# Clamping of the second gate moved from VectorE to GpSimd, and one low part of the down weights moved in VectorE's order

**Profiler page.** The page is one execution under the profiler, slowest core; times in us unless marked ns, Lnnn a source line. Parts: engine busy times, 40 slices in busy tenths (PEclk is TensorE's granted clock), DMA queues, the critical chain, the costliest instruction groups (busy, mean ns, idle before and its releaser), DMA issues.

```text
span 155.9 us, 3369 instructions; the slowest of 8 cores (154.8 to 155.9 us)
## 1 busy us (share of the span) xinstructions
PE 150.0 (96%) x979; PEld 138.8 (89%) x979; DVE 105.0 (67%) x230; ACT 98.3 (63%) x174; POOL 64.0 (41%) x50
## 2 busy tenths in 40 slices
PE   6899999999999999999999999999999999999983
PEld 6798988898998989988898998899999999999983
DVE  0346546972067620576269847799999999999963
ACT  3536565479376595866596265976888886856220
POOL 2112093399999599999999100000000000000400
PEclk9999999999999999999999999999999999999999
DMA  3999999999996000499995008999999200000001
GB/s 50 202 303 319 326 336 318 341 315 328 325 367 229 11 0 0 128 335 296 296 321 211 0 6 196 296 306 323 342 323 367 83 0 0 0 4 0 0 2 38
DMA packets 8338, 29.78 MB, mean 191 GB/s; under 512 B 1024, under 2 KB 1664, under 8 KB 7808
## 3 DMA queue, kind: packets, MB, share of 16 engines
q1 hardware_dynamic: 8032, 29.30, 58.8%
q10 hardware_dynamic: 288, 0.26, 0.7%
HBM read 29.43 MB, written 0.13 MB: 190 GB/s over the span
## 4 chain that ended last, share of the span: by engine, by line
PE 84%; DVE 5%; DMA 5%; issue 2%; ACT 1%; SPq 1%; POOL 0%; DVEq 0%; ACTq 0%; POOLq 0%
PE bank L1206 6%; PE bank L1207 6%; PE bank L1215 6%; DMA x_rest<-x 5%; PE bank L945 5%; PE bank L947 5%; PE bank L946 5%; PE bank L1049 5%; PE bank L1050 5%; PE bank L1056 5%; PE bank L999 5%; PE bank L1030 5%; PE bank L1228 4%; PE bank L1072 3%; PE bank L973 3%; PE bank L1236 3%
## 5 line engine op out<-in xcount | busy, mean ns | idle before, releaser
L705 DVE TENSOR_TENSOR gu_lo<-gu,we_hi 128x768 fp32r<-128x768 f32 x24 | 26.2, 1094 | 0.0
L476 POOL TENSOR_TENSOR down<-down,gates 128x768 f32<-128x768 f32 x1 | 1.9, 1851 | 58.0 <-PE bank L1215 58.0
L547 ACT ACTIVATE we_hi<-gu 128x768 fp32r<-128x768 f32 x32 | 25.3, 846 | 0.0
L1206 PE MATMUL bank<-we_hi,h_hi 128*128 128x384 f32 x64 | 22.8, 356 | 0.0
L1207 PE MATMUL bank<-gu_lo,h_hi 128*128 128x384 f32 x64 | 21.6, 338 | 0.0
L406 POOL TENSOR_TENSOR probs<-probs,row_inv 128x512 f32<-128x512 f32 x16 | 16.4, 1052 | 4.7 <-DVE row_inv L728 4.7
L1215 PE MATMUL bank<-we_hi,h_lo 128*128 128x384 f32 x64 | 16.4, 338 | 0.0
L659 ACT ACTIVATE ht_hi<-bank 128x384 fp32r<-128x384 f32 x15 | 7.4, 491 | 14.1 <-PE bank L1228 14.0
L732 DVE TENSOR_TENSOR pt_lo<-bank,pt_hi 128x512 fp32r<-128x512 f32 x16 | 10.7, 688 | 7.5 <-ACT pt_hi L510 7.3
L890 DVE SCALAR_TENSOR_TENSOR hidden<-bank,routing,silu_g 128x96 f32<-128x96 f32 x64 | 15.8, 313 | 0.0
L502 ACT ACTIVATE probs<-bank,neg_max 128x512 f32<-128x512 f32 x16 | 11.0, 687 | 7.6 <-DVE neg_max L723 7.6
(11 more groups left out here) (141 smaller groups left out, 363.3 us busy)
## 6 DMA issues: line engine op xcount, KB each, us to landing
gu<-experts SPq DMA_DIRECT2D x16, 768.0 KB, 14.7
down<-experts SPq DMA_DIRECT2D x16, 384.0 KB, 14.9
wvo<-wvo SPq DMA_DIRECT2D x4, 1024.0 KB, 10.7
wqk<-wqk SPq DMA_DIRECT2D x7, 512.0 KB, 10.5
wmod_b<-wmod SPq DMA_DIRECT2D x1, 768.0 KB, 9.5
wqk<-wqk SPq DMA_DIRECT2D x2, 256.0 KB, 7.7
wmod_shift_a<-wmod SPq DMA_DIRECT2D x1, 256.0 KB, 5.7
wmod_scale_a<-wmod ACTq DMA_DIRECT2D x1, 256.0 KB, 5.9
```

What stands on the lines that cost most here:

```text
L547: nc.scalar.activation(we_hi[n % EARLY][:, part, :], gu[n % PLACES][:, part, :], ACT.Copy).then_inc(we_hi_done[part], 1)
L705: nc.vector.tensor_tensor(gu_lo[n % PLACES][:, part, :], gu[n % PLACES][:, part, :], we_hi[n % EARLY][:, part, :].bitcast(F32), ALU.subtra ...
L1206: nc.tensor.matmul(bank_cols, h2_hi[:, c, :], we_hi[n % EARLY][:, part, cols], start=(c == 0), stop=False)
```

**Timings so far.**

| what | value |
| --- | --- |
| time, median of 3 runs | 158.35 us (157.73 to 161.81) |
| time of the profiled execution | 157.4 us |
| its span, first to last instruction, slowest core | 155.9 us (cores 154.8 to 155.9) |
| granted TensorE clock | 1.0, on core 0 0.998 |
| busy: PE, DVE, ACT, POOL | 150.0, 105.0, 98.3, 64.0 us |
| DVE busy from 100 to 140 us | 40.0 of 40 us |
| PE busy from 100 to 104 us, and from 104 to 146 us | 3.62 of 4 us, and 42.0 of 42 us |
| POOL busy after 92 us | 1.85 us, one instruction |

**Computes.**

```python
sa, ca, ga, sb, cb, gb = (mod[:, 0], mod[:, 1], mod[:, 2], mod[:, 3], mod[:, 4], mod[:, 5])
ga = (2 * (ga >= 0) - 1) * jnp.maximum(jnp.abs(ga), 0.25)
gb = (2 * (gb >= 0) - 1) * jnp.maximum(jnp.abs(gb), 0.25)
h = _layernorm(x, axis=-1) * (1 + ca) + sa
x = x + ga * _L0_attn_ref(h, L0_attn_Wqkv, L0_attn_Wout)
h = _layernorm(x, axis=-1) * (1 + cb) + sb
x = x + gb * _L0_ffn_ref(h, ...)      # sum over experts of routing * (silu(h Wg) * (h Wu)) Wd
```

**Change tried.** Three things are changed. The first gate's clamping stays on VectorE as it was. The second gate's, four VectorE instructions ahead of the loop's first weighing, becomes four GpSimd instructions, which start once groups 0 and 1 have their up products. The low part of group 14's down weights is made after the weighing of group 14 instead of before it.

```diff
+            def clamp_second_gate():
+                g = gates[:, 1, :]
+                pool.wait_ge(gates_done, 1)
+                pool.wait_ge(rows_copied, 2)
+                pool.wait_ge(up_ready, 2)
+                nc.gpsimd.tensor_scalar(gate_sign[:], g, 0.0, 0.5, ALU.is_ge, ALU.subtract).then_inc(gate_step, 1)
+                pool.wait_ge(gate_step, CLAMP_STEPS - 1 + 1)
+                nc.gpsimd.tensor_tensor(gate_size[:], gate_sign[:], g, ALU.mult).then_inc(gate_step, 1)
+                pool.wait_ge(gate_step, CLAMP_STEPS - 1 + 2)
+                nc.gpsimd.tensor_scalar(gate_size[:], gate_size[:], 0.5 * GATE_MIN, 4.0, ALU.max, ALU.mult).then_inc(gate_step, 1)
+                pool.wait_ge(gate_step, CLAMP_STEPS - 1 + 3)
+                nc.gpsimd.tensor_tensor(g, gate_sign[:], gate_size[:], ALU.mult).then_inc(gates_done, 1)
...
             low(3)
             output_low(3)
+            clamp_second_gate()
             pool.wait_ge(gates_done, 2)
             pool.wait_ge(up_ready, EG - 1)
...
             for n in range(EG + 1):
-                if n == 0:
-                    for step in range(CLAMP_STEPS):
-                        clamp_gate(1, step)
                 if 1 <= n <= EG:
                     weigh(n - 1)
                 if n == 12:
                     low_down(10)
+                if n == 15:
+                    low_down(14)
...
                 if n == 14:
                     low_down(13)
-                    low_down(14)
```

More of the change, by code:

```diff
@@ L756, in copy_gate, with clamp_first_gate @@
                 nc.vector.tensor_copy(gates[:, i, :], src).then_inc(rows_copied, 1)
-            def clamp_gate(i, step):
-                g = gates[:, i, :]
+            def clamp_first_gate(step):
+                g = gates[:, 0, :]
                 if step == 0:
-                    dve.wait_ge(rows_copied, i + 1)
+                    dve.wait_ge(rows_copied, 1)
                     nc.vector.tensor_scalar(gate_sign[:], g, 0.0, 0.5, ALU.is_ge, ALU.subtract).then_inc(gate_step, 1)
@@ L766, in clamp_gate @@
                 elif step == 2:
-                    dve.wait_ge(gate_step, i * 3 + 2)
+                    dve.wait_ge(gate_step, 2)
                     nc.vector.tensor_tensor(gate_size[:], gate_size[:], g, ALU.max).then_inc(gate_step, 1)
                 else:
-                    dve.wait_ge(gate_step, i * 3 + 3)
+                    dve.wait_ge(gate_step, CLAMP_STEPS - 1)
                     nc.vector.scalar_tensor_tensor(out=g, in0=gate_sign[:], scalar=2.0, in1=gate_size[:],
@@ L814, in _ @@
                     if g == 0 and j < 2:
-                        clamp_gate(0, 2 * j)
-                        clamp_gate(0, 2 * j + 1)
+                        clamp_first_gate(2 * j)
+                        clamp_first_gate(2 * j + 1)
                     if g + 1 < HG:
```

**Outcome.** The kernel needs nearly the same time, 0.31% less.

With the change the kernel takes 157.31 us (median of 18 runs), before it 157.69 us (18 runs). The ratio is 0.9969, 95% interval 0.9957 to 0.9981: 0.5 us faster, between 0.3 and 0.7 us. The prediction said 157.5 us.

The account below looks back on a forecast made before the run. TensorE was taken to bound the expert loop, VectorE costing time only in two waits. A gain of about 0.5 us, 0.39 at the start and the rest at the end, took 158.0 us to 157.5 us, between 156.7 and 158.7 us.

Parts of the forecast that it names:

- The first wait goes; it is worth 0.39 us: Start of the expert loop: TensorE's wait for the first weighted hidden values goes, a gain of 0.39 us.
- At most 0.87 us is to be had: Whole expert loop: VectorE costs time only in TensorE's two waits, 0.39 us and 0.48 us, at most 0.87 us.
- VectorE starts the loop 0.85 us earlier: Loop's first weighing: held by the first silu, about 99.4 us, not until 100.29 us, so VectorE starts some 0.85 us earlier.
- GpSimd takes most of that away again beside VectorE's first low parts: Loop's start: four GpSimd instructions run beside VectorE's first low part, and most of the 0.85 us is lost again.
- The price (0.8 us lost over 1.0 us of overlap): Loop's end, two low parts beside GpSimd's scaling: 2.69 us, one alone 0.96 us; 0.8 us lost over about 1.0 us.
- The second wait goes, and a new one comes before group 15's transposes, because the low part still lies ahead of that weighing: Loop's end: group 14's weighing ends about 1 us earlier, VectorE's sum to group 15's is unchanged, so its transposes wait.
- GpSimd's earlier scaling gives VectorE back 0.35 us: Loop's end: scaling starts 0.39 us earlier, overlaps group 13's low part less, and gives VectorE back some 0.35 us.
- a lead of VectorE (near zero): After the loop's start: most of VectorE's 0.85 us lead is expected lost again beside the four GpSimd instructions.

**Why the time was predicted well, and which steps were not.**

The kernel became 0.5 us faster (ratio 0.9969, 0.9957 to 0.9981; 157.31 us against 157.69 us). The prediction was 157.5 us, a gain of about 0.5 us, in a range of 156.7 to 158.7 us.

Some words first. VectorE "weighs" a group by multiplying its up values with silu and routing weight, and TensorE's transposes of that group wait for it. A "low part" is VectorE's subtraction that makes the second half of a weight split in two. GpSimd's "scaling" is its one instruction late in the loop, which multiplies group 15's down weights by the second gate. Distances are counted from the start of the instruction that writes the routing weights, just ahead of the loop.

**The main cause.** The gain is TensorE's first wait of the expert loop, which the clamping's move took away. With the second gate's clamping gone from VectorE, the first weighing comes 0.64 us earlier and the first transposes 0.54 us (3.15 to 2.61 us). Nothing in the loop gives that back, so GpSimd's scaling of group 15's weights, which starts when TensorE has made group 14's up product, also starts 0.58 us earlier (45.78 to 45.20 us). VectorE's low part of group 13 cannot end until that scaling has, and the rest of VectorE's last instructions follow it without a gap up to group 15's weighing, 0.57 us earlier. The last product begins 0.61 us earlier (53.40 to 52.79 us). With the clamping on GpSimd alone it began 0.57 us earlier; with the low part's move alone, 0.04 us. So the second half of the change gave next to nothing.

**"The first wait goes; it is worth 0.39 us": right in kind, small in size.** The wait shown in the trace was 0.39 us, what was gained was 0.54 us. The second wait shows the same: shown as 0.48 us, it made the stretch from the start of the last matmuls ahead of group 14's transposes to those transposes 0.99 us (147.97 to 148.96 us before), against 0.36 us without a wait (148.00 to 148.36 us after), a cost of 0.63 us. The new wait shows it a third time: 0.44 us shown, and the transposes begin 0.60 us later than in the run that left the scaling out and had no wait. The idle time shown left out about 0.15 us of the loss each time.

**"At most 0.87 us is to be had": too low.** That was the sum of the two waits shown. With group 14's low part put behind group 15's weighing the last product began 1.00 us earlier than on the kernel before (52.40 us), and with GpSimd's scaling left out and no wait left 1.22 us earlier (52.18 us). The change took half of that.

**"VectorE starts the loop 0.85 us earlier": 0.64 us.** The first weighing stood 1.91 us behind the routing weights' instruction and now stands 1.27 us behind it. The estimate took it to start 0.44 us after the start of the silu that it needs; it starts 0.68 us after it (99.58 to 100.26 us).

**"GpSimd takes most of that away again beside VectorE's first low parts": wrong, and the step that failed.** The lead was still 0.46 us at the low part of group 13. With the clamping left out altogether VectorE was only 0.12 us earlier there. The price (0.8 us lost over 1.0 us of overlap) was carried over from a case of another kind: at the end, a GpSimd instruction of 1.85 us begins first and a low part that comes late waits for its end. In the loop's start two of the four low parts begin first or nearly so, and take 0.95 and 0.94 us, as without the clamping. Beside them it is GpSimd that waits: its 128x256 products, begun at 102.12 and 105.53 us in the profile after the change, both ended 0.60 us after the low part beside them. The other two low parts do wait for GpSimd, but its instruction has only 0.22 and 0.21 us to go, and they take 1.04 and 1.02 us.

**"The second wait goes, and a new one comes before group 15's transposes, because the low part still lies ahead of that weighing": right.** The new wait is 0.44 us. With the low part put behind group 15's weighing the wait was gone and the last product began 0.39 us earlier than with the change; the ratio to the kernel before was 0.9953 (0.9932 to 0.9975).

**"GpSimd's earlier scaling gives VectorE back 0.35 us": right in direction, but it is not an extra.** It is the whole of what moves the end. With one more instruction on VectorE, which made it 0.32 us late, VectorE's two last weighings and the last product moved by 0.02 us at most; with the clamping left out, which made it 0.12 us early, they did not move by more than 0.01 us. The prediction added a lead of VectorE (near zero) and a give-back (0.35 us). In truth the later of two things counts, VectorE's own arrival or the scaling's end, and here it was the scaling's end, worth 0.57 us. That the total came out near is in part luck: with the true lead of 0.46 us the same sum would have moved VectorE's last weighing by 0.81 us.

What makes the low part long is GpSimd's instruction, and only what is left of it counts. The low part took 0.96 us with the scaling left out. With it, it ended 0.81 us after GpSimd's instruction, whether it had begun 1.01 us before that instruction's end (it then took 1.82 us, without the clamping), 0.90 us (1.71 us, with the change) or 0.60 us (1.41 us, with one more VectorE instruction). The two that waited at the loop's start ended 0.82 and 0.81 us after it. So each lost what GpSimd had left to do, less about 0.14 us. The low part reads two tensors from SBUF, and so did every VectorE instruction that waited. The Trainium skill, "SBUF — State Buffer", section "Who interferes with whom", states that a VectorE instruction with two SBUF inputs and a GpSimd instruction that reads SBUF share a port which the first to begin holds for its whole instruction, and that the other blocks. This case's traces agree with the distances above, and in the other direction with GpSimd's two products. VectorE's instructions with one of their inputs in PSUM did not wait: the low part of the transposed hidden values, begun at 144.69 us in the midst of GpSimd's scaling (144.19 to 146.05 us), took 0.54 us, elsewhere 0.53 to 0.56 us.

What stays open: that the idle time shown leaves out part of a wait's cost is read from positions in the traces; no run tested it by itself. No run moved the scaling's start alone either; that it sets the end is shown by moving VectorE's arrival, which changed nothing, and by leaving the scaling out, which brought group 15's weighing 0.79 us forward. The positions of the last two runs named (clamping left out, one more VectorE instruction) come from one profiled execution each, in which the 8 cores agree within 0.07 us.

**What to carry to other kernels.**

Before pricing work that is taken from a busy engine, look for the first place behind it where that engine meets something else that is fixed by another engine: as long as that other thing ends last, what the engine gains or loses up to there is wiped out. Here 0.12 us more and 0.32 us less of a lead changed nothing at the end. Moving an instruction from ahead of one weighing to ahead of the next moves the wait with it; it has to go behind the last one that TensorE waits for. When a VectorE instruction with two SBUF inputs runs beside a GpSimd instruction that reads SBUF, ask which begins first, and price what the first has left to do when the second comes, not the number or the length of the instructions: here four GpSimd instructions of 128x256 cost VectorE at most 0.2 us, and one of 128x768 cost it 0.76 us.

**What the runs showed of the hardware that was not expected.**

- GpSimd's instruction with one tensor input was slower than the one with two: 128x256 with two scalar steps took 1.08 us beside VectorE's weighing, while a product of two tensors of 128x256 ended 0.60 us after VectorE's low part was over. VectorE took 0.29 us for the instruction with two scalar steps on the kernel before.
- Positions in a program that hangs on fixed signals repeat far better than its time: from the routing weights' instruction to the last product, 50 us later, the 8 cores of one kernel differ by at most 0.05 us, while the spans of the cores differ by 0.9 us or more.
- A low part that had to wait for GpSimd ended 0.81 us after it, less than the 0.94 to 0.96 us that it takes alone.
